# A layer chain with a state-space scan: its last batch gets an ending of its own, and sums move from GpSimd to accumulating DMAs

**Profiler page.** How to read it: one execution, slowest core, us unless ns; L and a number is a source line. 1 busy time by engine, 2 the same in 40 slices (tenths; PEclk the granted TensorE clock), 3 DMA queues, 4 the chain that set the end, 5 groups by cost and what they waited for, 6 DMA issues and landing times.

```text
span 1565.9 us, 21809 instructions
## 1 busy us (share of the span) xinstructions
PE 1356.2 (87%) x6810; PEld 922.6 (59%) x6810; DVE 1043.7 (67%) x1564; ACT 960.5 (61%) x1781; POOL 916.7 (59%) x417
## 2 busy tenths in 40 slices
PE   2899986999997998999989999899899676349997
PEld 1566644899843555555655555556555453239996
DVE  5566526233241798999899998998899976462332
ACT  0222230344324999898998999989989985004433
POOL 1101001455300799979989799899898968314553
PEclk9999998899998999999999999999999898669999
DMA  9100023676330495894976949949679489246672
GB/s 294 68 27 13 27 94 101 189 210 212 109 106 15 96 219 123 193 206 110 223 162 151 218 117 202 219 106 222 143 169 219 124 192 218 61 166 192 203 210 88
DMA packets 98244, 235.65 MB, mean 150 GB/s; under 512 B 10649, under 2 KB 41502, under 8 KB 85600
## 3 DMA queue, kind: packets, MB, share of 16 engines
q0 software_dynamic: 21376, 119.30, 34.9%
q1 hardware_dynamic: 72544, 111.42, 23.2%
q10 hardware_dynamic: 4224, 3.67, 0.7%
HBM read 116.65 MB, written 18.88 MB: 87 GB/s over the span
## 4 chain that ended last, share of the span: by engine, by line
PE 59%; DVE 11%; ACT 9%; issue 8%; POOL 6%; DMA 4%; SPq 1%; ACTq 1%; POOLq 0%; DVEq 0%
PE ps L1435 10%; PE ps L1179 10%; PE ps L1375 9%; PE ps L1384 8%; PE ps L1464 4%; DVE arena L1127 4%; POOL arena L445 4%; PE ps L1204 4%; ACT arena L689 3%; ACT arena L699 3%; PE ps L1508 2%; DMA arena<-c_rows 2%; PE ps L1195 2%; PE ps L1241 2%; PE ps L1334 2%
## 5 line engine op out<-in xcount | busy, mean ns | idle before, releaser
L445 POOL TENSOR_TENSOR arena<-arena 128x2048 f32<-128x2048 f32 x98 | 462.6, 4722 | 126.4 <-DVE arena L1127 86.4
L1127 DVE TENSOR_TENSOR_SCAN arena<-arena,ps 128x512 f32<-128x512 f32 x392 | 471.2, 1211 | 64.3 <-PE ps L1179 52.0
L1179 PEld LDWEIGHTS ps<-cst,arena 128*128 128x128 f32 x2428 | 302.9, 145 | 333.7 <-issue 212.4
L1179 PE MATMUL ps<-cst,arena 128*128 128x128 f32 x2428 | 376.9, 283 | 91.8 <-ACT arena L699 41.4
L689 ACT ACTIVATE arena<-arena,a_neg 128x512 f32<-128x512 f32 x512 | 366.1, 715 | 47.1 <-DVE arena L1127 36.2
L699 ACT ACTIVATE arena<-arena,m_bt 128x512 f32<-128x512 f32 x512 | 363.2, 710 | 0.9 <-PE ps L1179 0.9
L1435 PE MATMUL ps<-arena,tapw 128*128 128x512 f32 x512 | 258.8, 604 | 0.3 <-ACT arena L648 0.3
L414 POOL DMA_INDIRECT arena<-rows,arena x78 | 76.2, 977 | 187.3 <-DVE arena L981 163.9
L1001 DVE TENSOR_TENSOR arena<-ps,arena 128x256 f32<-128x256 f32 x78 | 33.2, 425 | 203.6 <-PE ps L1384 197.5
L1127 DVE TENSOR_TENSOR_SCAN x<-arena,ps 128x512 f32<-128x512 f32 x120 | 144.0, 1211 | 21.7 <-PE ps L1179 17.6
L1375 PEld LDWEIGHTS ps<-arena 128*128 128x128 f32 x1248 | 155.1, 196 | 3.8
(11 more groups left out here) (160 smaller groups left out, 1574.1 us busy)
## 6 DMA issues: line engine op xcount, KB each, us to landing
arena<-in_W SPq DMA_DIRECT2D x94, 512.0 KB, 4.1
arena<-arena POOLq DMA_DIRECT2D x45, 1024.0 KB, 8.6
arena<-c_rows SPq DMA_DIRECT2D x128, 256.0 KB, 3.9
x<-arena POOLq DMA_DIRECT2D x29, 1024.0 KB, 8.6
arena<-x POOLq DMA_DIRECT2D x15, 1024.0 KB, 9.4
rows<-x SPq DMA_DIRECT2D x16, 512.0 KB, 3.3
x<-x POOLq DMA_DIRECT2D x7, 1024.0 KB, 8.6
x<-residual SPq DMA_DIRECT2D x12, 512.0 KB, 5.5
```

Source lines behind the costliest of these rows:

```text
L445: g.tensor_tensor(h, h, m_c[i % RC].unsqueeze(1).to_broadcast([P, KI, SEQ]), ALU.mult)\
L1127: v.tensor_tensor_scan(out=h[:, k, :], data0=m_a[g % RA], data1=ps[SCAN_BANK[g % 3]][:, :], initial=0.0, op0=ALU.mult, op1=ALU.add).then_i ...
L1179: return t.transpose(bank, src[:, k * P:(k + 1) * P], ident)
```

**Timings so far.**

| What | Value |
|---|---|
| Median of three runs | 1565.58 us |
| Profiled execution, its own time | 1567.65 us |
| Span of the profile | 1565.9 us |
| Busy: TensorE, VectorE, ScalarE, GpSimd | 1356.2, 1043.7, 960.5, 916.7 us |
| GpSimd products by the C rows, L445, 128 of them | 462.6 + 140.8 us, mean 4.7 us |
| VectorE scans, L1127, 512 of them | 471.2 + 144.0 us, mean 1.21 us |
| Mean granted clock of TensorE | 0.95 |
| 550 to 680 us: TensorE, VectorE, ScalarE, GpSimd busy | 120.20, 118.39, 123.42, 119.52 us of 130 |
| 1330 to 1400 us: TensorE, VectorE, ScalarE, GpSimd busy | 27.59, 41.51, 2.29, 14.41 us of 70 |

**Reference program.**

```python
# x: (8, 512, 256) float32; DI = 512 inner channels, 16 states
x = x + attention(layernorm(x))     # linear attention, 16 heads, elu + 1 features
x = x + moe(layernorm(x))           # top-1 of 8 experts, 256 -> 512 -> 256
x = x + mamba(layernorm(x))         # below
x = x + moe(layernorm(x))           # the same weights again

def mamba(x):
    xc, z = split(x @ in_proj_w.T)
    u = conv1d(xc, 4 taps, 512 -> 512 channels) + conv_b
    dt = clip(sigmoid(u @ dt_w.T + dt_b), 1e-4, 1)
    B, C = u @ B_w.T, u @ C_w.T
    for t in range(512):
        state = exp(clip(dt[t] * A)) * state + dt[t] * B[t] * u[t] + 1e-6    # (512, 16) per batch
        y[t] = sum_over_states(state * C[t]) + D * u[t]
    return (y * silu(z)) @ out_w.T
```

**Change tried.** Five things change. At the start, ScalarE no longer waits for x and issues the six state-space loads; SyncE does, behind the expert weights, and VectorE takes the statistics of batches 2 to 7 inside attention batch 0. In the attention loop TensorE turns the next batch ahead of the output projection of the batch before. Each layer norm's inverse root takes three Newton steps, not four. In the state-space layer SyncE issues a state's C row ahead of the other transfers of that turn, and states 14 and 15 are summed by accumulating DMAs too. The last batch has an ending of its own: VectorE multiplies the last state, TensorE sums the two chains and state 14 through the identity in PSUM, and VectorE and TensorE go on from slot to slot.

```diff
-LINKS = NS // 2 - 2
+LINKS = NS // 2 - 1
-FEED_PAIR = ([...], [(0, 1)] * 6 + [(2, 3), (6, 7)])
+FEED_PAIR = ([...], [(0, 1)] * 6 + [(4, 5), (0, 1)])
+BACK_AT = (1, 2, 5, 6)
+Y_LAST, OUT_LAST = (4, 5, 0, 1), (2, 3, 6, 7)
...
 # SyncE, start
+            for dst, name in ((zw, "zw"), (dtw, "dtw"), (bcw, "bcw"), (outw, "outw")):
+                sp.dma_start(dst[:, :, :], T[name]...).then_inc(S("ld_m"), 16)
+            sp.dma_start(a_neg[:, :, :], T["A_log"]).then_inc(S("ld_m"), 16)
+            sp.dma_start(mvec[:, :, :], T["mvec"]).then_inc(S("ld_m"), 16)
 # SyncE, state-space layer, for every state n of batch b
                     if i >= RC:
                         sp.wait_ge(S("m_cp"), i - RC + 1)
+                    sp.dma_start(m_c[i % RC], c_rows[b % 2][n].partition_broadcast(P))...
                     if n == NS - 4 and b:
                         sp.wait_ge(S("m_xupd"), 2 * b)
                         store_rows(1, b - 1)
...
-                    if b == BATCH - 1 and n in (1, 5):
+                    if b == BATCH - 1 and n in BACK_AT:
...
-                    sp.dma_start(m_c[i % RC], c_rows[b % 2][n].partition_broadcast(P))...
 # GpSimd
-                if i % NS >= NS - 2:
-                    g.tensor_tensor(m_h[H[first]], m_h[H[first]], m_h[H[i]], ALU.add).then_inc(S("m_end"), 1)
-                    return
                 g.dma_start(m_h[H[first]], m_h[H[i]], accum_op=ALU.add).then_inc(S(f"m_chain{i % 2}"), 16)
-            for i in range(BATCH * NS):
+            for i in range(BATCH * NS - 1):
                 c_product(i)
-                if i % NS >= 2:
+                if i % NS >= 2 and i < BATCH * NS - 2:
                     add_on(i)
 # ScalarE, start
-            a.wait_ge(S("ld_x1"), 16 * (BATCH - 1))
-            for dst, name in ((zw, "zw"), (dtw, "dtw"), (bcw, "bcw"), (outw, "outw")):
-                a.dma_start(dst[:, :, :], T[name]...).then_inc(S("ld_m"), 16)
-            a.dma_start(a_neg[:, :, :], T["A_log"]).then_inc(S("ld_m"), 16)
-            a.dma_start(mvec[:, :, :], T["mvec"]).then_inc(S("ld_m"), 16)
 # VectorE
-                for _ in range(4):
+                for _ in range(3):
...
+                else:
+                    v.wait_ge(S("ld_x2"), 16 * (BATCH - 2))
+                    for c in range(2 * CPB, 2 * CPB + EARLY):
+                        row_stats(c)
                 a_kvbias(b)
                 a_qfeature(b)
                 a_kfeature(b)
+                if not before:
+                    first_stats(2 * CPB + EARLY, NCH, 2 * CPB)
...
-            v.wait_ge(S("ld_x1"), 16 * (BATCH - 1))
-            first_stats(CPB, NCH)
+            v.wait_ge(S("ld_x1"), 16)
+            first_stats(CPB, 2 * CPB)
...
 # m_add: VectorE adds a chain's sum
-                v.wait_ge(S("m_end"), 2 * b + odd + 1)
+                v.wait_ge(S(f"m_chain{odd}"), 16 * LINKS * (b + 1))
...
+            def m_last_product(k):
+                v.wait_ge(S("m_scan"), SLOTS * BATCH)
+                v.wait_ge(S(f"m_cl{(NS * BATCH - 1) % RC}"), 16 * (NS * BATCH // RC))
+                h = m_h[H[NS * BATCH - 1]][:, k, :]
+                v.tensor_tensor(h, h, m_c[(NS * BATCH - 1) % RC], ALU.mult).then_inc(S("m_end"), 1)
+            def m_last_skip(k):
+                v.wait_ge(S("m_ysum"), k + 1)
+                v.scalar_tensor_tensor(out=ps[Y_LAST[k]], in0=m_u[..][:, k, :], scalar=mvec[:, 2, k:k + 1],
+                                       in1=ps[Y_LAST[k]], op0=ALU.mult, op1=ALU.add).then_inc(S("m_y0"), 1)
+            def m_last_add(k):
+                ...
+                v.tensor_tensor(ps[Y_LAST[k]], ps[Y_LAST[k]], m_h[H[NS * BATCH - 1]][:, k, :], ALU.add)
+            def m_last_final(k):
+                ...
+                v.scalar_tensor_tensor(out=m_sz[:, k, :], in0=ps[Y_LAST[k]], scalar=0.5, in1=m_sz[:, k, :],
+                                       op0=ALU.mult, op1=ALU.mult).then_inc(S("m_y"), 1)
...
-            for q in range(FINAL_AT[-1] + 1):
-                m_close(BATCH - 1, q)
-            for h in range(2):
-                m_update(BATCH - 1, h, OUT_BANK[h])
-            for c in range(CPB):
-                m_stat(BATCH - 1, c)
+            for k in range(KI):
+                m_last_product(k)
+            for k in range(KI + 1):
+                if k < KI:
+                    m_last_skip(k)
+                if k:
+                    m_last_final(k - 1)
+                if k < KI:
+                    m_last_add(k)
+            for c in range(CPB + 1):
+                if c < CPB:
+                    m_last_update(c)
+                if c:
+                    m_last_stat(c - 1)
 # TensorE, attention loop
                 if before:
                     a_oturn(b - 1, b)
-                    a_out(b - 1)
                 if more:
                     a_turn(b + 1)
+                if before:
+                    a_out(b - 1)
                 a_kvmm(b)
 # TensorE, behind the last scan
+            def y_sum(buffer, k, start, stop):
+                mm = t.matmul(ps[Y_LAST[k]][:, :], ident, m_h[buffer][:, k, :], start=start, stop=stop)
+                ...
+            t.wait_ge(S("m_xupd"), 2 * (BATCH - 1))
+            t.wait_ge(S("m_chain0"), chained(end - 4))
+            for k in range(KI):
+                ...
+                y_sum(H[first], k, True, False)
+            t.wait_ge(S("m_cp"), end - 1)
+            for k in range(KI):
+                y_sum(H[end - 2], k, False, False)
+            t.wait_ge(S("m_chain1"), chained(end - 3))
+            for k in range(KI):
+                y_sum(H[first + 1], k, False, True)
+            for k in range(KI):
+                t.wait_ge(S("m_y"), KI * (BATCH - 1) + k + 1)
+                for c in range(CPB):
+                    mm = t.matmul(ps[OUT_LAST[c]][:, 0:D], m_sz[:, k, c * P:(c + 1) * P], outw[:, k, :], ...)
+                    ...
             x_turn(1, BATCH - 2)
             logits(1, BATCH - 2)
             lg_turn(1, BATCH - 2)
-            for h in range(2):
-                for i in range(2 * KI):
-                    m_out(BATCH - 1, h, i)
             x_turn(1, BATCH - 1)
...
```

More of the change, by code:

```diff
@@ L90 @@
 RING, WR = 4, 4
+EARLY = 8
 FEED_ORDER = (tuple(range(BATCH)), (4, 5, 0, 1, 2, 3, 6, 7))
-FEED_PAIR = ([((0, 4), (5, 1), (2, 3))[i % 3] for i in range(BATCH)], [(0, 1)] * 6 + [(2, 3), (6, 7)])
+FEED_PAIR = ([((0, 4), (5, 1), (2, 3))[i % 3] for i in range(BATCH)], [(0, 1)] * 6 + [(4, 5), (0, 1)])
 FEED_AT = (2, 10, 18, 26, 34, 42)
+BACK_AT = (1, 2, 5, 6)
 IN_LAST = len(FEED_AT)
+Y_LAST, OUT_LAST = (4, 5, 0, 1), (2, 3, 6, 7)
 def h_buffers():
@@ L315, in _ @@
                     sp.dma_start(cst[:, :], T["cst"]).then_inc(S("ld_cst"), 16)
-                sp.dma_start(x[:, b * CPB:(b + 1) * CPB, :], xin[:, b]).then_inc(S(f"ld_x{min(b, 1)}"), 16)
-            sp.wait_ge(S("ld_x1"), 16 * (BATCH - 1))
+                sp.dma_start(x[:, b * CPB:(b + 1) * CPB, :], xin[:, b]).then_inc(S(f"ld_x{min(b, 2)}"), 16)
+            sp.wait_ge(S("ld_x2"), 16 * (BATCH - 2))
             load_ffn(sp, 0)
+            for dst, name in ((zw, "zw"), (dtw, "dtw"), (bcw, "bcw"), (outw, "outw")):
+                sp.dma_start(dst[:, :, :], T[name].rearrange("(k p) n -> p k n", p=P)).then_inc(S("ld_m"), 16)
+            sp.dma_start(a_neg[:, :, :], T["A_log"]).then_inc(S("ld_m"), 16)
+            sp.dma_start(mvec[:, :, :], T["mvec"]).then_inc(S("ld_m"), 16)
             def store_rows(r, b):
@@ L339, in _ @@
             sp.wait_ge(S("row_zeroed"), 32)
-            sp.dma_start(ipw, T["ip_x"].rearrange("(k p) d -> p k d", p=P)).then_inc(S("ld_ipw"), 16)
+            sp.dma_start(ipw, T["ip_x"].rearrange("(k p) d -> p k d", p=P)).then_inc(S("ld_cw0"), 16)
             for k in range(TAPS):
@@ L360, in _ @@
                         sp.wait_ge(S("m_cp"), i - RC + 1)
+                    sp.dma_start(m_c[i % RC], c_rows[b % 2][n].partition_broadcast(P)).then_inc(S(f"m_cl{i % RC}"), 16)
                     if n == NS - 4 and b:
@@ L371, in _ @@
                             .then_inc(S("ld_again"), 16)
-                    if b == BATCH - 1 and n in (1, 5):
[L373 to L376, removed]
-                            sp.wait_ge(S("m_y0"), KI * (BATCH - 1))
[L378 to L382, removed]
+                    if b == BATCH - 1 and n in BACK_AT:
+                        k = BACK_AT.index(n)
+                        sp.wait_ge(S("f1_rows"), 16 * RING)
+                        sp.wait_ge(S("m_exp"), SLOTS * (BATCH - 1))
+                        if k >= 2:
+                            sp.wait_ge(S("m_y0"), KI * (BATCH - 1))
+                        sp.dma_start(staged[k], xs[1][k * SEQ:(k + 1) * SEQ].rearrange("(c p) d -> p c d", p=P))\
+                            .then_inc(S(f"ld_back{k // 2}"), 16)
+            sp.wait_ge(S("m_xupd"), 2 * (BATCH - 1) + CPB)
             store_rows(1, BATCH - 1)
@@ L477, in _ @@
             a.dma_start(bq, T["bq"]).then_inc(S("ld_a"), 16)
```

(72 more changed lines are left out.)

**Predicted.** The kernel was taken as a sequence of stages, each part of the change priced where it acts: 13 + 5 + 2 + 22 + 3 = 45 us gained, 1520.6 us before rounding. Predicted 1520 us, range 1503 to 1537.

**Outcome.** New time over old: 0.9769, so faster.

| | before | after |
|---|---|---|
| Median | 1565.51 us (1564.69 to 1570.91) | 1532.24 us (1526.46 to 1535.97) |
| Ratio, with its 95% interval | | 0.9769 (0.9744 to 0.9793) |
| Profiled execution, and its span | 1567.65, 1565.9 us | 1535.97, 1534.2 us |

The change is worth 33 us by the medians. The profiled execution of the changed kernel is the longest of its four, 4 us above the median, and a part of those 4 us is named further down.

A forecast was written before the change was run, and what follows sets the result against it.

The forecast's parts named there:

- The start: Before the first attend: state-space loads moved to SyncE let ScalarE's first copy start at about 14 us, gaining 13 us.
- The attention loop: Attention batches: the next batch's turn, 0.89 us, fills TensorE's gap behind ScalarE's copy in six batches, gaining 5 us.
- One Newton step fewer: Layer norms: one step fewer, 0.7 us each, saves 2 us over three layer norms on the path.
- The end: Behind the last scan: GpSimd's last product and both sums leave the path, last update 20 to 24 us after; net 22 us.
- the last batch's lag: Last state-space batch: C rows ahead of other transfers let GpSimd lag less; counted within the end's net 22 us.
- the feeds' 4 us: Behind the last update: two feeds now follow each other, giving back 4 us of the end's gain.
- The middle: State-space batches: two sums of 4.5 us per batch leave GpSimd; of 63 us freed, 3 us counted as gain.
- The feared outcome: Seven batches: closing DMAs stall scans by 7 us each, 49 us lost, about 1569 us; slower by over 0.5%: chance 0.02.

**Why the prediction was right, and where its terms were not.**

1520 us were predicted, 1503 to 1537 as the range; 1532.24 us were measured. The direction and the range held. The gain was put at 45 us and measured at 33 us.

**The main cause** is in two places. Behind the last scan 17.2 us went away (52.0 us to 34.8 us from its end to the ranking of the second expert layer), and 11.9 us at the start (first attend at 43.7 us, not 55.6). With the changed start alone the old kernel took 1556.7 us, a ratio of 0.993 (0.9908 to 0.9952). Behind the last scan no single part did it. From the kernel before, three steps add up to the 17.2 us: issuing the C rows first took off 4.3 us (47.7 us behind the scan); adding the closing sums by DMA, together with the staged loads singly, the changed start, the new order of the attention loop and the shorter Newton iteration, another 5.2 us (42.5 us, the changed kernel without its own ending); the own ending the last 7.7 us. They depend on each other: with the C rows put back behind the other transfers, the changed kernel needed 41.4 us there, so the order that is worth 4.3 us alone is worth 6.6 us beside the rest. What the parts have in common is GpSimd's backlog: at the last scan's end it had 24.7 us of products and sums left before, and 2.5 us after. That these 5.2 us come from the sums is argued from where GpSimd and the last DMA were done (the last DMA had landed 15.3 us behind the last scan, where GpSimd's last sum had ended 24.7 us behind it); no run tried it apart from the singly issued loads. The changed start alone shifted this stretch by 1.2 us (50.8 us), so a difference of about 1 us there has no cause.

**The start**, put at 13 us: 11.9 us in the trace. The reason given held in the main: ScalarE's first copy moved from 30.8 to 15.3 us, and the first attend moved by less, because VectorE has statistics and a layer norm in between. The copy was expected at about 14 us; it came 1.3 us later because ScalarE loads a table first (13.96 us, 1.28 us long). Three other kernels with the same start and three Newton steps had their first attend at 42.2 to 42.4 us, so the 11.9 us are the low end of what this start gave (up to 13.4 us).

**The attention loop**, put at 5 us for a turn of 0.89 us in six batches: 2.1 us in this trace (142.4 to 140.3 us from first to last attend), but 5.1 us in the traces of two other kernels with the same loop (137.3 us). The mechanism was right: from the second attend on, the batches follow each other every 19.83 us in every trace with the new order, and every 20.70 us before (the last one 18.2 us in both). The 3 us between the traces lie in the first batch alone, 22.95 us in the changed kernel and 19.97 us in the changed kernel without its own ending; TensorE's granted clock in the 10 us behind the first attend was 0.69 in the first and 1.00 in the second, as told below.

**One Newton step fewer**, put at 2 us over three layer norms on the path: this step failed in part. Two layer norms at the start are on the path once the loads have moved, and they gave 1.3 us. The first, from the first statistics to the scaling, took 5.1 us with four steps (the kernel before with the changed start alone) and 4.5 us with three; the second, from its sixteen statistics to the last mask scale, 10.1 and 9.4 us. That gain is part of what is counted under the start. At the expert layers there was almost nothing to gain. In the kernel before, the first operation behind the layer norm (L917, the scaling of the logits) had waited 16.86 us for ScalarE at the first expert layer, and at the second the layer norm ended only 0.2 us behind ScalarE's copy of the logits (1368.07 and 1367.89 us). At the second, in the changed kernel, the layer norm ends at 1330.4 us and that operation starts at 1335.72 us, held by the two feeds. From the timelines of the kernel before, 195 to 245 us, and of the changed kernel, 190 to 230 us:

```profile
235.19 0.43 DVE L917 TENSOR_TENSOR arena<-arena,vals 128x256 f32<-128x256 f32 x1 [16.86 <-ACT arena L555]
```

```profile
221.11 0.43 DVE L922 TENSOR_TENSOR arena<-arena,vals 128x256 f32<-128x256 f32 x1 [17.57 <-ACT arena L554]
```

**The end**, put at 22 us with the last batch's lag and the feeds' 4 us counted in: measured 17.2 + 5.0 = 22.2 us, the 5.0 us in the last batch (114.0 to 109.0 us). The last update was expected 20 to 24 us behind the last scan and came at 21.6 us; the feeds gave back 3.6 us (10.0 us from the start of the last update to the ranking before, 13.6 us after). The reason given for the last batch, that GpSimd lags less with the C rows first, was half wrong, so its size came out right partly by luck. It is shorter mostly because GpSimd no longer begins it with batch 6's closing sums: with those sums given back it took 112.1 us, and with the C rows put back behind it stayed at 109.1 us. The remaining 2 us have no clear cause: the kernel before with only the C rows first took 112.3 us, and with only the start changed, which touches nothing there, 112.9 us.

**The middle**, put at 3 us of gain: this step failed, the batches gave nothing. From the first scan to batch 6's first gating the changed kernel's trace is 3.0 us longer (699.8 against 696.9 us). What GpSimd was freed of became waiting for scans: 73 us between 550 and 1190 us, against 34.7 us with the closing sums of batches 0 to 6 given back to it. Leaving these sums out altogether gave 613.9 us for six batches, the same as before. The longer pattern (84.4 us to batch 0's gating, then 615.5 us for six batches) is also that of the kernel before with only the C rows' order changed, which has no closing DMA at all, and 82.8 and 614.0 us are found with all the closing DMAs. So the 3 us are not a cost of the DMAs. For the first 1.4 us and the six batches of these two kernels the trace shows a lower clock, told of below. That the scans wait for TensorE, and TensorE for ScalarE, was read rightly; 3 us should still not have been counted from it.

**What the sum did not hold**: from the last attend to the first scan the trace is 0.9 us longer (310.7 to 311.6 us), and the second expert layer 0.7 us (194.2 to 194.9 us; 193.4 to 198.3 us over the eight traces). The shortfall in the profiled execution adds up: 45 less 1.1 (start), 2.9 (loop), 2 (Newton, whose gain is in the start already), 6.0 (middle), 0.9 and 0.7, plus 0.2 (end) gives 31.6 us, and the spans differ by 31.7 us.

The feared outcome, closing DMAs that land behind VectorE's adds and stall each batch by 7 us, did not come: the same six batches take 614.0 us with closing DMAs in every one of them (the changed kernel with the old ending) and 613.9 us with no closing sum at all.

**What to carry to other kernels.**

Ask how much work an engine off the path still has when the last producer ends: GpSimd's freed time was worth nothing in the middle of the loop, while at the end, where nothing hides it, shortening its backlog of 24.7 us went along with most of the gain. Before shortening a chain of small operations, look at the idle time of the operation that reads it: with 17 us of waiting for another engine behind a layer norm, one Newton step fewer gains nothing there. A saving that is read in one trace can be moved by some us in the next by TensorE's clock; cut both traces into stages and compare the same stage over several kernels before giving 3 us a cause.

**What the runs showed of the hardware that was not expected.**

**Stages of one and the same code differed by 1.4 to 3 us where TensorE's clock differed.** The first attend matmuls began after 4.23 us of idle time in the changed kernel and after 2.56 us in the one with the old ending, whose code is the same up to there. From the window 43 to 48 us of the first and 42 to 47 us of the second (PE, PEld, DVE, ACT and POOL busy, granted clock, DMA share, GB/s), and the matmuls in the second:

```profile
43.00:48.00 5.00, 4.28 (x17) 4.12 (x18) 1.89 (x9) 0.00 (x0) 2.35 (x1) 0.51 0.31 87
```

```profile
42.00:47.00 5.00, 4.70 (x23) 3.27 (x24) 3.68 (x13) 0.20 (x1) 2.35 (x1) 1.00 0.31 87
...
42.30 2.13 PE L1254 MATMUL ps<-arena 128*128 128x136 f32 x16 [2.56 <-DVE arena L859]
```

At a granted clock of 0.51, the 1.2 GHz level, the 16 matmuls took 3.99 us; at 1.00, 2.4 GHz, 2.13 us. The Trainium skill, "TensorE: Matmul & The Clock Gate", section "What's actually happening", says that the clock is set by how busy TensorE has been recently; the trace agrees, with the lower clock behind the longer gap. A third trace, of the kernel before with the changed start alone, lies between them: 2.83 us for the 16 matmuls behind 3.24 us of idle time.

The state-space layer shows the same twice. In the 10 us from the first scan on the clock was 0.75 to 0.76 in three traces, which took 84.3 to 84.4 us from there to batch 0's first gating, and 0.90 to 0.92 in the five others, which took 82.8 to 83.0 us. From the changed kernel, then from the changed kernel with the C rows put back behind:

```profile
495.62:505.62 10.00, 10.00 (x33) 5.47 (x33) 6.28 (x6) 6.87 (x12) 1.46 (x1) 0.76 0.00 0
```

```profile
492.26:502.26 10.00, 10.00 (x40) 5.42 (x40) 7.77 (x7) 8.41 (x14) 3.03 (x1) 0.92 0.00 0
```

In the 25 us behind batch 0's gating the clock was 0.86 in the changed kernel (580 to 605 us), whose next batch took 105.2 us and six batches 615.5 us, and 1.00 in the one with the C rows behind (575 to 600 us), with 102.4 and 614.0 us:

```profile
580.00:605.00 25.00, 19.83 (x86) 12.26 (x87) 18.81 (x20) 22.33 (x38) 18.41 (x8) 0.86 0.99 219
```

```profile
575.00:600.00 25.00, 19.76 (x98) 12.18 (x99) 21.50 (x22) 24.86 (x43) 21.27 (x8) 1.00 1.00 217
```

TensorE was as busy but got through 86 matmuls, not 98, and ScalarE through 38 activations, not 43. The kernel before with only the C rows first shows the 0.86 and the 105.2 us too. It does not explain every 615.5 us: with the closing sums given back to GpSimd the clock was 1.00 there and the batch took 102.4 us, and the six batches still took 615.5 us, as none of them was one of the 101.2 to 101.3 us batches that every other trace has. Why is open.

**A small VectorE operation stood for a whole GpSimd one.** From the timeline of the changed kernel, 12 to 62 us:

```profile
14.51 2.34 POOL L413 TENSOR_TENSOR x<-x,arena 128x1024 f32<-128x1024 f32 x1 [5.59 <-DMA arena<-in_bq]
14.55 2.31 DVE L788 SCALAR_TENSOR_TENSOR nw<-nw 128x4 f32<-128x4 f32 x1
...
17.30 0.16 DVE L788 SCALAR_TENSOR_TENSOR nw<-nw 128x4 f32<-128x4 f32 x1
```

The same operation on 128 x 4 elements took 2.31 us beside GpSimd's sum and 0.16 us without it. The Trainium skill, "SBUF — State Buffer", section "Who interferes with whom", says that a VectorE instruction with two inputs in SBUF contends with a GpSimd instruction that reads SBUF; the trace agrees. Here it is off the path, since VectorE then waits for x until 21.66 us.
